# Filling the idle lanes of a convolution block by transfers and packing the rest by three rows

**Profile.** How to read it: one execution, slowest core, us unless ns; L and a number is a source line. 1 busy time by engine, 2 the same in 40 slices (tenths; PEclk the granted TensorE clock), 3 DMA queues, 4 the chain that set the end, 5 groups by cost and what they waited for, 6 DMA issues and landing times.

```text
span 2602.7 us, 45284 instructions
## 1 busy us (share of the span) xinstructions
PE 2334.6 (90%) x18148; PEld 2089.1 (80%) x18148; DVE 1416.9 (54%) x3341; ACT 835.6 (32%) x1298; POOL 331.2 (13%) x367
## 2 busy tenths in 40 slices
PE   3999999999999999999999990899999999972686
PEld 3999939939932699999999990899999999971454
DVE  4546565565665444444555559544444555567755
ACT  7933353353365600443003453200442000002342
POOL 3212202302300460000000007300000000000210
PEclk9999999999999999999999995899999999986898
DMA  6500000005002500000000008400000000029945
GB/s 120 87 10 1 1 1 1 1 1 97 1 1 49 110 13 1 1 1 1 1 1 1 1 1 278 98 1 1 1 1 1 1 1 1 1 53 266 310 136 145
DMA packets 79144, 117.28 MB, mean 45 GB/s; under 512 B 11216, under 2 KB 60592, under 8 KB 76048
## 3 DMA queue, kind: packets, MB, share of 16 engines
q1 hardware_dynamic: 71648, 110.76, 17.3%
q10 hardware_dynamic: 7184, 3.84, 0.6%
q0 software_dynamic: 128, 0.01, 0.0%
HBM read 64.25 MB, written 50.33 MB: 44 GB/s over the span
## 4 chain that ended last, share of the span: by engine, by line
PE 83%; DVE 10%; ACT 3%; issue 1%; SPq 1%; DMA 1%; POOL 0%; ACTq 0%; DVEq 0%; POOLq 0%
PE bank L1062 19%; PE bank L1063 17%; PE bank L1064 17%; PE bank L950 15%; PE bank L1025 7%; PE bank L955 3%; DVE stats L1201 3%; ACT work L707 2%; PE bank L967 2%; PE bank L1176 1%; DVE image L1460 1%; PE bank L1148 1%; DVE image L1423 1%; SPq L371 1%; DMA band<-in_x 1%
## 5 line engine op out<-in xcount | busy, mean ns | idle before, releaser
L1409 DVE TENSOR_TENSOR image<-bank,image 112x128 f32<-112x128 f32 x2032 | 659.6, 325 | 713.2 <-PE bank L1064 713.2
L1062 PE MATMUL bank<-image,scan_wt 112*112 112x128 f32 x4064 | 809.9, 280 | 10.0 <-ACT image L804 6.7
L1063 PE MATMUL bank<-image,scan_wt 112*112 112x126 f32 x4064 | 771.6, 271 | 0.0
L1064 PE MATMUL bank<-image,scan_wt 112*112 112x126 f32 x4064 | 770.6, 270 | 0.0
L1063 PEld LDWEIGHTS bank<-image,scan_wt 112*112 112x112 f32 x4064 | 582.1, 176 | 0.0
L1062 PEld LDWEIGHTS bank<-image,scan_wt 112*112 112x112 f32 x4064 | 567.6, 175 | 16.1 <-ACT image L804 7.1
L1064 PEld LDWEIGHTS bank<-image,scan_wt 112*112 112x112 f32 x4064 | 579.1, 176 | 0.0
L950 PE MATMUL bank<-work 112*128 112x192 f32 x2304 | 422.6, 332 | 12.0 <-issue 12.0
L707 ACT ACTIVATE work<-image,gn_shift,gn_scale 48x567 f32<-48x567 f32 (+5 forms) x384 | 335.8, 907 | 269.0 <-PE bank L955 165.5
L950 PEld LDWEIGHTS bank<-work 112*128 112x128 f32 x2304 | 373.5, 192 | 14.8 <-issue 14.3
L800 ACT COPY work<-image 48x256 f32 x192 | 80.3, 418 | 685.6 <-PE bank L1064 685.2
(11 more groups left out here) (163 smaller groups left out, 1756.0 us busy)
## 6 DMA issues: line engine op xcount, KB each, us to landing
work<-saved SPq DMA_DIRECT2D x64, 384.0 KB, 9.4
image<-flat_rows SPq DMA_DIRECT2D x4, 3072.0 KB, 16.0
out<-image SPq DMA_DIRECT2D x8, 1536.0 KB, 8.2
flat_rows<-image SPq DMA_DIRECT2D x46, 192.0 KB, 7.1
saved<-image SPq DMA_DIRECT2D x20, 384.0 KB, 7.8
band<-in_x SPq DMA_DIRECT2D x16, 384.0 KB, 5.4
work<-in_x SPq DMA_DIRECT2D x16, 384.0 KB, 5.5
saved<-image SPq DMA_DIRECT2D x8, 768.0 KB, 8.1
```

Source lines behind the costliest of these rows:

```text
L1062: mm(dst, wt[:, 1], src, start=True, stop=False)
L1063: mm(dst[:, 1:J2, :], wt[:, 0], src[:, 0:J2 - 1, :], start=False, stop=False)
L1064: mm(dst[:, 0:J2 - 1, :], wt[:, 2], src[:, 1:J2, :], start=False, stop=True).then_inc(s_prod[g], 1)
L1409: v.tensor_tensor(line(g, along_w, at), prod, line(g, along_w, src), ALU.add).then_inc(s_state[g], 1)
```

**Old kernel.**

| what | value |
|---|---|
| time, median of 3 runs | 2611.26 us (2608.7 to 2611.35) |
| the profiled execution, its own time | 2604.49 us |
| its span in the profile | 2602.7 us |
| TensorE busy | 2334.6 us, 90% of the span |
| VectorE busy | 1416.9 us, 54% |
| ScalarE busy | 835.6 us, 32% |
| mean granted clock of TensorE | 0.959 |
| convolution products, keys, whole (L950) | 2304 instructions, 422.6 us busy |
| convolution products, output (L1025) | 1152 instruction records, 260.3 us busy |
| longest small-row transfers, flat_rows<-image (192 KB) | median 7.1 us from issue to landing |

**Computes.**

```python
x = x + L0(gn(x))                  # attention over channels: the change acts here
x = x + L1(gn(x))                  # row and column recurrences
x = x + L2(gn(x))                  # the same with other weights
x = x + L3(gn(x))                  # a gated MLP over tokens

def L0(x):                         # 48 channels, one head
    qkv = conv1x1(x, qkv_w)                      # 48 -> 144
    qkv = conv3x3_depthwise(qkv, dw_w)           # padding 1
    q, k, v = split(qkv)                         # 48 channels each, 128*128 positions
    q, k = q / norm(q), k / norm(k)              # over the positions
    attn = softmax(q @ k.T * temperature)        # 48 x 48
    return conv1x1(attn @ v, proj_w)
```

**Patch.**

`blk_z` now uses all 128 lanes: 16 channels of the neighbouring column on each side are put into the two idle lane groups by two transfers from SBUF to SBUF for each block (`fill`). The other 32 channels of each side are packed by all three rows into `blk_2` (96 lanes), the middle row by ScalarE (`middle_row`), the upper and lower by VectorE (`pack`). `blk_n` goes. There are three `blk_z` buffers instead of two, and image 0 is packed too. Loads, fills, constants, scan weights and saves share the queue of SyncE in a new order; the first half is saved in eight pieces. `v_taps` is made by 42 VectorE operations instead of 18.

```diff
@@ sync @@
+            def fill(g):
+                m = g % Z_BUFS
+                sp.wait_ge(s_stage, g + 1)
+                for gap, channels, to, of in GAPS:
+                    dst, src = (blk_z[m][r, J2:J2 + 2 * (BLK + 1) * J2].rearrange("p (k j) -> p k j", j=J2)
+                                for r in (gap, channels))
+                    sp.dma_start(dst[:, :, to:to + J2 - 1], src[:, :, of:of + J2 - 1]).then_inc(s_fill[m], 16)
+            for c in range(3 * FOUR):
+                load(c)
+            for g in range(NBLK):
+                fill(g)
+                if 1 <= g < 6:
+                    for c in range(FOUR * (g + 2), FOUR * (g + 3)):
+                        load(c)
...
@@ scalar @@
-                    for buf, part, d, e in ((blk_z, slice(0, P), (0, J2), (0, J2)),
-                                            (blk_n, LO, (0, J2 - 1), (1, J2)), (blk_n, HI, (1, J2), (0, J2 - 1))):
-                        dst = buf[m][part, sub * ZSUB + kk0 * J2:sub * ZSUB + (kk0 + rows) * J2]
...
+                    dst = blk_z[m][0:P, sub * ZSUB + kk0 * J2:sub * ZSUB + (kk0 + rows) * J2]
...
+            def middle_row(g):
+                act.wait_ge(s_stage, g + 1)
+                for side in range(2):
+                    last = nc.scalar.copy(packed(g % 2, 1, side), quarter(g % Z_BUFS, 1, side))
+                last.then_inc(s_pack_a, 1)
...
+            for g in range(2, BLOCKS):
+                block_used(act, g - 2)
+                middle_row(g)
...
+                if g + 1 < BLOCKS:
+                    stage(g + 1)
+                if g < 6:
+                    for c in range(LOADS + 4 * g, LOADS + 4 * g + 4):
+                        split(c)
...
@@ tensor, keys @@
-                        prods = [(buf, dy, s, dk) for buf in range(2) for dy, s, dk in conv_rows(sub)
-                                 if packed is None or buf == 0 or dy == 2]
-                        for t, (buf, dy, s, dk) in enumerate(prods):
+                        for dy, s, dk in conv_rows(sub):
                             o = s * ZSUB + (1 + 2 * (kp + c) + dk) * J2
...
-                        for side in range(0 if packed is None else 2):
+                            mm(dst, blk_z[g % Z_BUFS][:, o:o + 2 * J2], qk_w[:, dy], start=(dy == 0), stop=False)
+                        for side in range(2):
...
@@ tensor, output @@
+                    pe.wait_ge(s_fill[g % Z_BUFS], 32 * (g // Z_BUFS + 1))
+                    pe.wait_ge(s_pack_a, g + 1)
+                    pe.wait_ge(s_pack, 2 * g + 2)
...
-                        for side, cols in enumerate((LO, HI)):
-                            prods.append((cols, out_w2[:, side, :], blk_2[n % 2][:, side, sub, :]))
-                        for side, cols in enumerate((LO, HI)):
-                            prods.append((cols, out_w[1][:, 2, cols], blk_n[n % 2][:, o:o + BLK * J2]))
...
+                            last = mm(bank_out[sub][cols, :], out_w2[:, side, :], blk_2[g % 2][:, side, sub, :],
+                                      start=False, stop=True)
...
@@ vector @@
-                    v.tensor_copy(blk_2[n % 2][HI, side], rows[:, :, J2:(BLK + 1) * J2])
-                    v.tensor_copy(blk_2[n % 2][LO, side, 0], rows[:, 1, 0:BLK * J2])
-                    last = v.tensor_copy(blk_2[n % 2][LO, side, 1], rows[:, 0, J2:(BLK + 1) * J2])
+                    for dy in (0, 2):
+                        last = v.tensor_copy(packed(g % 2, dy, side), quarter(g % Z_BUFS, dy, side))
                     last.then_inc(s_pack, 1)
...
+            pack(0)
             for i in range(PAIRS):
                 take_pair(0, i)
                 if 1 <= i <= (NB - 1) * LOADS:
                     x_stats(LOADS + i - 1)
+                if i % 4 in (1, 2) and i // 4 < NBLK - 1:
+                    pack(i // 4 + 1, (i % 4 - 1,))
```

More of the change, by code:

```diff
@@ L72 @@
 SLOTS = (0, 2, 5, 8, 11, 14)
-N_CONST = 10
+N_CONST = 15
+BLOCKS = 2 * NB * NBLK
+Z_BUFS = 3
+TAIL = 2 * C // 3
 SAVES = 4
 KEPT = 5
-WORK = 13904
+WORK = 13952
 SLICE = 6
@@ L151, in cut @@
             return v
[L154 to L162, removed]
-        at += 3 * C
[L164 to L167, removed]
-        at += 2 * QK
[L169 to L173, removed]
+        in_bufs = [band[:, :, :].rearrange("p a b -> p (a b)")[:, 0:IN_COLS], scan_area[:, :]]
+        blk_z = [cut(i * 2 * ZSUB, [2 * ZSUB]) for i in range(Z_BUFS)]
+        at = Z_BUFS * 2 * ZSUB
+        blk_2 = [cut(at + i * 4 * BN, [4 * BN], 96).rearrange("p (e s n) -> p e s n", e=2, s=2) for i in range(2)]
+        at += 8 * BN
+        qkv_sb = cut(at, [3 * C])
+        at += 3 * C
+        qkv_2 = cut(at, [QK], 96)
+        at += QK
+        qk_w = cut(at, [3, 2 * QK])
+        qk_w_taps = qk_w.rearrange("p d (t s c) -> p d t s c", t=2, s=2)
+        at += 6 * QK
+        qk_w2 = cut(at, [2, QK], 96)
+        at += 2 * QK
+        v_taps = cut(at, [9, 128], C)
+        at += 9 * 128
+        v_taps2 = cut(at, [2, 96], C)
+        at += 2 * 96
+        out_w = cut(at, [3, QK])
+        out_w_sides = out_w.rearrange("p d (s c) -> p d s c", s=2)
+        at += 3 * QK
+        out_w2 = cut(at, [2, C], 96)
         at += 2 * C
-        dw_sb = cut(at, [9, 3 * C], P)
-        at += 27 * C
+        dw_sb = cut(at, [9, 3 * C])
+        qk_sb = [cut(at + i * 4 * QK, [4 * QK]) for i in range(2)]
+        square = [cut(at + (2 + i) * 4 * QK, [4 * QK]) for i in range(2)]
+        at += 16 * QK
         gram = cut(at, [QK], QK)
@@ L186, in build @@
         at += J2
[L187 to L190, removed]
         band_tail = band[:, :, :].rearrange("p a b -> p (a b)")[:, IN_COLS:]
         norm_sum = [band_tail[:, i * 4 * QK:(i + 1) * 4 * QK] for i in range(2)]
-        assert at <= WORK - IN_COLS, at
+        assert at <= WORK, at
         nat = cut(0, [CHUNK], P)
@@ L257, in build @@
         s_pack = sem("s_pack")
+        s_pack_a = sem("s_pack_a")
+        s_fill = [sem(f"s_fill{i}") for i in range(Z_BUFS)]
         s_qk = sem("s_qk")
@@ L378, in hidden_views, with conv_block, out_block, block_used @@
                     bank[2 + i][:, :].rearrange("p (t g c) -> p t g c", t=4, g=4))
-        TAPS = [(LO, 0, 0, 1), (LO, 1, 0, 0), (HI, 0, 0, 2), (HI, 1, 0, 1), (LO, 1, 1, 2), (HI, 0, 1, 0)]
+        def conv_block(b, n):
+            return n if b == 0 else NBLK + (b - 1) * 2 * NBLK + n
+        def out_block(b, n):
+            return 2 * NBLK + b * 2 * NBLK + n if b < NB - 1 else BLOCKS - NBLK + n
+        def block_used(eng, g):
+            phase, n = divmod(g - NBLK, NBLK)
+            if phase % 2 and phase > 0 or phase == 2 * NB - 2:
+                eng.wait_ge(s_conv, 2 * NBLK + phase // 2 * 2 * NBLK + 2 * (n + 1))
+            else:
+                eng.wait_ge(s_qk, 4 + (phase // 2 + 1 if phase >= 0 else 0) * PAIRS + 4 * (n + 1))
+        GAPS = [(slice(C, HALF), slice(HALF + TAIL, P), 1, 0), (slice(P, 128), slice(TAIL, C), 0, 1)]
+        def quarter(m, dy, side):
+            part = (slice(HALF, HALF + TAIL), slice(0, TAIL))[side]
+            if dy == 1:
+                rows = blk_z[m][part, :].rearrange("p (s n) -> p s n", s=2)[:, :, J2:(BLK + 1) * J2]
+            else:
+                at = (dy // 2 + 1) * J2
+                rows = blk_z[m][part, at:at + 2 * (ZSUB - J2)].rearrange("p (s n) -> p s n", s=2)[:, ::-1, 0:BLK * J2]
+            cols = (slice(0, J2 - 1), slice(1, J2))[side]
+            return rows.rearrange("p s (k j) -> p s k j", j=J2)[:, :, :, cols]
+        def packed(m, dy, side):
+            rows = blk_2[m][dy * TAIL:(dy + 1) * TAIL, side].rearrange("p s (k j) -> p s k j", j=J2)
+            return rows[:, :, :, (slice(1, J2), slice(0, J2 - 1))[side]]
+        TAIL_TAPS = [(slice(TAIL, HALF), 0, 0), (slice(HALF + TAIL, 128), 1, 2)]
+        TAPS = [(LO, 0, 1), (LO, 1, 0), (HI, 0, 2), (HI, 1, 1)]
         def conv_rows(sub):
@@ L392, in _, with load @@
             sp.wait_ge(s_gap, 2)
[L393 to L400, removed]
+            def load(c):
+                m, b, k = c % FOUR, c // LOADS, c % LOADS
+                sp.wait_ge(s_split, c + 1)
+                sp.dma_start(in_bufs[m % 2][m // 2 * HALF:m // 2 * HALF + C, :],
+                             rows[b, :, k * IN_COLS:(k + 1) * IN_COLS]).then_inc(s_load[m], 16)
+            def fill(g):
[12 more added lines that the diff above has]
+                        load(c)
             gate_consts = [(gdw_sb, gdw.partition_broadcast(128)), (gam_sb, gamma.partition_broadcast(128)),
@@ L416, in _, with scan_weights @@
             assert len(gate_consts) == N_GATE
-            for dst, src in gate_consts:
-                sp.dma_start(dst, src).then_inc(s_gate_w, 16)
+            for g in range(NBLK, 2 * NBLK):
+                fill(g)
+                for dst, src in gate_consts[(g - NBLK) * 5:(g - NBLK + 1) * 5]:
+                    sp.dma_start(dst, src).then_inc(s_gate_w, 16)
             sp.wait_ge(s_b2_spread, 16 * 8)
```

(163 more changed lines are left out.)

126 lines of the change are left out of this document (31 added, 95 removed).

**After the run.** The edit saved 5.2% of the run time.

The changed kernel takes 2475.44 us (median of 4 runs, 2469.92 to 2476.8) against 2610.14 us (4 runs, 2608.7 to 2611.35) for the kernel before: 134.7 us less, a ratio of 0.9476 with a 95% interval of 0.946 to 0.9492. The profiled executions, whose spans are 2473.6 and 2602.7 us, differ by 129.1 us.

The account below looks back on a forecast made before the run. The prediction took TensorE to bound the first layer: savings of 34, 61 and 56 us sum to 151, less about 4, 10 and 5 us given back, for 2480 us, from 2455 to 2535.

Parts of the forecast that it names:

- 19 given back: Losses set against the gain: about 4 us at the first block, some 10 in image 0, some 5 in softmax waits.
- A pair of the keys falls to 3.2 us: Key passes: 12 instructions at 0.164 us, 8 at 0.12 and 0.3 for the Gram product make 3.2 us a pair.
- half-width product: Key passes: an instruction of a half-width product was put at about 0.12 us, against 0.164 for a whole one.
- The keys of image 0 save 34 us less some 10: Keys of image 0: 32 x 1.05 = 34 us saved; some 10 lost to ScalarE's 13.5 us a block and VectorE's packing.
- The keys of images 1 to 3 save 61 us: Keys after image 0: 96 pairs, each 0.64 us shorter, save 61 us.
- softmax waits: Softmax waits that shorter work no longer hides were to cost some 5 us more.
- The output passes save 56 us: Output passes: each of 32 blocks falls by a fifth from 8.75 us, 32 x 1.75 = 56 us.
- The first block starts 4 us later: Start of the kernel: the first block waits for its fill and more weight operations, about 4 us.
- Slow fills as the strongest way to slower: Fills of about 15 us would cost 32 output blocks 6 us each and stall image 0: about 2680 us; slower 0.05.
- The 9 us that the three buffers were reckoned to allow: Fills ahead of every block: the time the two transfers could take with three buffers, reckoned at 9 us.

**Why the prediction was right, and where its steps missed.**

The forecast was 2480 us, from 2455 to 2535, with an expected gain of 151 us and 19 given back. It came to 2475.44 us. **The main cause is what it named: TensorE bounds the first layer, and it has fewer products to do.** With one product of zero weights put back into every chunk of the keys, the changed kernel took 2540.49 us, and with one round put back into the output convolution 2529.1 us: 65 and 54 us of the 134.7 came back, though the new feeding of the blocks stayed. In image 0, where six whole products of a chunk had become three whole and two of half the columns, the first gives back only one, so the two need not add up to the whole.

- *A pair of the keys falls to 3.2 us (from 4.27 in image 0 and 3.84 after it).* Right: the starts of the Gram products after are 3.18 or 3.19 us apart wherever no wait falls between. The half-width product was estimated at 0.12 us an instruction; four of them take 0.42.
- *The keys of image 0 save 34 us less some 10.* The size was nearly right, at 26.9 us; the reason given was in the main wrong, and so the size is in part luck. The step that failed is that ScalarE, needing 13.5 us a block, would hold TensorE's 12.8 back. It did need 13.1, but it ran some 10 us or more ahead of TensorE, a lead that the image does not use up, and leaving its middle-row copies out changed nothing (block 14.06 us, 2479.36 us). VectorE's packing was named beside it, without a wait or a size of its own. What held TensorE was the place of VectorE's packing: two turns of 3.8 us next to each other, just ahead of a block change. Moved one pair earlier, the block took 12.75 us and the kernel 2465.63 us. Turning packing and statistics round within a pair gained nothing (2476.57 us).
- *The keys of images 1 to 3 save 61 us.* Too much: 48 us. The step took the new pitch for all pairs and counted 5 us for softmax waits. In the trace of image 2, three of the seven block changes now cost 0.35 us and two 0.18, where they cost nothing. One more, behind the softmax arithmetic on VectorE, has a wait of 1.5 us for a packing copy and makes a pair of 4.94 us; this is the softmax wait that was counted. The products of the tap weights, 22 in place of 18, stand in one pair of the pass: it took 5.9 us before, at the longer work, and takes 5.83 where TensorE's clock stays up and 7.45 where it falls behind them, as in image 2 (below). Block changes, added products and clock had no term in the sum.
- *The output passes save 56 us.* They saved 61. The round itself was sized rightly: with it put back the passes of images 0 and 1 grew by 12.9 us each. The missing term is the waits of the old feeding: such a pass, at five rounds, takes 69.1 us with the new feeding and took 71.9 with the old one. The old trace had it: in the output of image 0 TensorE waited three times for 0.7 us, and in the chain of waits of that pass 20.1% were ScalarE's staging of the next block. Whether the third buffer or the shorter staging (two passes of ScalarE for a block in place of six) removed it wasn't tried apart.
- *The first block starts 4 us later.* It started 4.5 us later, behind the weight operations and the first packing on VectorE; with the fills left out it started no earlier (48.1 against 47.6 us).
- *Slow fills as the strongest way to slower.* They did not come: a fill lands in 2.8 us (median; the slowest took 6.5), and leaving all fills out gave 2474.05 us, the same time. The 9 us that the three buffers were reckoned to allow were never called on.

In sum the gross gain fell short in the keys and was larger in the outputs, and these misses offset each other within a few microseconds, so part of the closeness of 2475.44 us to 2480 is luck.

**What to carry to other kernels.**

Where one engine is busy without a gap, count its instructions at the pitch of the chain and take the gain from there; then look at what must be ready at each hand-over, since shorter work uncovers waits that longer work hid. A high busy share is not a cause. ScalarE, busy for 13.84 of 14.07 us, was working ahead on its own list and was not the limit, and the cure was to move VectorE's packing one pair earlier, with no work removed. The packing of images 1 to 3 sits in the same late place, and moving it there as well is the next thing to try; what it would give is not shown.

**What the runs showed of the hardware that was not expected.**

**A VectorE copy and a GpSimd addition exclude each other.** In the output passes, where GpSimd is idle, a packing copy (32 x 1008 elements, from SBUF to SBUF) takes 0.675 us; in the keys of image 2 its mean is 1.005. The groups of VectorE in image 2's keys:

```profile
L1387 DVE COPY work<-work 32x1008 f32<-32x1008 f32 x32 | 32.2, 1005 | 0.5
```

and one such meeting in the timeline of the changed kernel:

```profile
349.03 1.36 POOL L647 TENSOR_TENSOR band<-band,work 128x384 f32<-128x384 f32 x1 [2.90 <-DVE work L1345]
349.55 1.39 DVE L1387 COPY work<-work 32x1008 f32<-32x1008 f32 x1
```

The addition ends at 350.39 and the copy at 350.94, 0.55 us later: the copy did little or nothing until the addition was over. All 51 copies of the changed kernel that began during an addition of GpSimd took 1.38 or 1.39 us and ended 0.54 or 0.55 us after it; the 154 that met none took 0.66 to 0.68. The Trainium skill says in "SBUF — State Buffer", section "Who interferes with whom", that a VectorE copy in a two-port mode and a GpSimd instruction take a shared pair of ports as an exclusive lock, so that the later one fully blocks. The trace agrees with it, at 1.39 us in place of about 0.68.

**TensorE's clock fell to its lower level (1.2 GHz) while TensorE was busy without a gap.** The granted clock in the keys of image 2, across 22 products of 48 columns for the tap weights (from 385.3 us; TensorE was busy throughout the 5 us before them too) and the stretch behind them (stretch, length, busy us of TensorE, its weight loads, VectorE, ScalarE and GpSimd, granted clock, DMA share, GB/s):

```profile
385.40:387.90 2.50, 2.50 (x23) 2.41 (x23) 2.35 (x4) 0.00 (x0) 1.48 (x1) 0.95 0.15 19
387.90:390.90 3.00, 3.00 (x12) 3.00 (x12) 0.52 (x1) 0.00 (x0) 0.00 (x0) 0.50 0.13 17
```

For 3 us after these small products the granted clock was 0.50, and six whole instructions took 2.29 us in place of 1.17. In image 3's keys the same 22 products were followed by a clock of 1.00 (first line below). So they were in image 2's keys with a product given back to every chunk (second line), and before the change, with 18 such products (third line):

```profile
555.60:558.60 3.00, 3.00 (x22) 2.95 (x22) 0.70 (x1) 0.00 (x0) 0.16 (x1) 1.00 0.32 98
...
422.60:425.60 3.00, 3.00 (x21) 2.95 (x21) 0.70 (x1) 0.00 (x0) 0.16 (x1) 1.00 0.11 16
...
447.40:450.40 3.00, 3.00 (x21) 2.95 (x21) 1.36 (x2) 0.00 (x0) 0.74 (x1) 1.00 0.00 0
```

What decides it is not shown. It is worth 1.6 us where it falls (111.7 against 110.0 us for the keys of images 2 and 3), and it does not always hit the same pass: with the fills left out image 3's keys took 111.7 us and image 2's 110.0.
